# Rows scaled on Pool, turned rows kept in PSUM, norms tile by tile and four banks for the first maxima

## What was changed

The sums of the context rows are taken one round sooner, and Pool scales these rows in place in the preparation. For the context rows of the first batch, ScalarE applies gamma and beta in place in the PSUM bank of the turn, and the low part is taken from there; the bank is given back by VectorE when that is done. The steps N of these rows leave the list. Both norms of the latent rows are taken tile by tile between the Mamba output tiles (g and j the first norm, l and n the second). The two memsets of ones go from VectorE to Pool, behind the norms. The maxima of the first head use four PSUM banks (two of `a_mx`, two of `a_st`), start when the first head's high queries are there, and have the last two key groups between them.

```diff
             pool.wait_ge(rstd_made, 1)
+            for t in range(CTX_T):
+                r = CL if t == CTX_T - 1 else P
+                nc.gpsimd.tensor_scalar(rows[0:r, t], rows[0:r, t], mv[0:r, t, 0:1], rstd[0:r, t:t + 1], ALU.subtract, ALU.mult)
...
-                if i == B:
+                if i == B - 1:
                     context_stats()
                 if i < B:
                     convolve(i, 1)
                     convolve(i, 2)
                 if b >= 0:
                     clip_dt(b)
-                if i == B:
+                if i == B - 1:
                     context_sums()
...
     early = []
-    for i in range(N_CTX + 3):
-        early += ([("N", 0, i)] if i < N_CTX else []) + ([("T", 0, i - 1)] if 0 < i <= N_CTX else [])
-        early += [("U", 0, i - 2)] if 1 < i <= N_CTX + 1 else []
-        early += [("V", 0, i - 3)] if 0 <= i - 3 < V_EARLY else []
-        early += [("K", 0, (i - 4) // 2)] if i in (4, 6, 8) else []
+    for i in range(N_CTX + 1):
+        early += [("T", 0, i)] if i < N_CTX else []
+        early += [("V", 0, i - 1)] if 0 <= i - 1 < V_EARLY else []
+        early += [("K", 0, i // 2 - 1)] if i in (2, 4, 6) else []
     steps = [[] for _ in range(NU + 16)]
     for u in range(NU):
         steps[u].append(("D", 0, u))
@@ -513,16 +515,22 @@
         steps[(q + 1) * 2 * NS + LAG_C].append(("Y", 0, q))
     for i, what in enumerate(early):
         at = i * (NU - 2) // len(early)
-        later = after_out if what[0] in "VK" else after_high if what[0] == "T" else 0
-        steps[at + later].append(what)
+        steps[at + (after_out if what[0] in "VK" else after_high if what[0] == "T" else 0)].append(what)
+        if what[0] == "T":
+            steps[at + after_out].append(("U",) + what[1:])
...
-    made += [("P", 0, t) for t in range(TT)] + [("G", 0, 0), ("J", 0, 0), ("L", 0, 0)]
-    made += [("N", 0, i) for i in range(N_CTX, len(PREP))]
+    for t in range(TT + 2):
+        made += [("P", 0, t), ("g", 0, t)] if t < TT else []
+        made += [("j", 0, t - 1), ("l", 0, t - 1)] if 0 <= t - 1 < TT else []
+        made += [("n", 0, t - 2)] if 0 <= t - 2 < TT else []
     for i in range(N_CTX, len(PREP)):
         made += [("T", 0, i)] + ([("U", 0, i - 1)] if i > N_CTX else [])
-    made += [("U", 0, len(PREP) - 1)]
-    made += [("Q", 0, 0)] + [("K", 0, i) for i in range(3, len(KC))]
-    return made + [("X", 0, i) for i in range(NX)] + [("M", 0, 0)]
+    made += [("U", 0, len(PREP) - 1), ("1", 0, 0), ("Q", 0, 0)]
+    for i in range(NX):
+        made += [("X", 0, i)]
+        made += [("K", 0, 3 + i // 4)] if i in (3, 7) else []
+    return made + [("M", 0, 0)]
...
+        def turned_first(what):
+            t, n, r, col = PREP[what[2]]
+            return ring[:, bank(what)].rearrange("p (k s) -> p k s", k=KD)[:, :, 0:n * r]
...
+        def mx_bank(g, i):
+            return (st if g == 0 and i % 4 >= 2 else mx)[:, i % 2]
...
+            def set_ones():
+                pool.wait_ge(ring_full, AT["P", 0, TT - 1] + 1)
+                pool.wait_ge(rstd_ready, POW["l", 0, TT - 1] + 1)
+                for i in range(2):
+                    s = nc.gpsimd.memset(k_one[i][DH:DH + 1, :].bitcast(F32), 1.0)
+                s.then_inc(ones_set, 1)
+                pool.wait_ge(ones_set, 2)
...
+                elif what[0] == "g":
+                    t = what[2]
+                    nc.gpsimd.tensor_tensor(end_rstd[:, t:t + 1], end_mv[:, t, 1:2], half[:, 0:1], ALU.pow).then_inc(rstd_ready, 1)
+                elif what[0] == "l":
+                    t = CTX_T + what[2]
+                    nc.gpsimd.tensor_tensor(rstd[:, t:t + 1], mv[:, t, 1:2], half[:, 0:1], ALU.pow).then_inc(rstd_ready, 1)
...
+                if c < N_CTX:
+                    made = turned_first(what)
+                    for k in range(KD):
+                        a = nc.scalar.activation(made[:, k], made[:, k], ACT.Identity, bias=gb[:, 1, k:k + 1], scale=gb[:, 0, k:k + 1])
+                    a.then_inc(turned_ready, 1)
+                    act.wait_ge(turned_ready, c + 1)
+                    nc.scalar.activation(kvh[:, :, col:col + n * r], made, ACT.Copy).then_inc(turned_high, 1)
+                    return
...
+                        if g == 0:
+                            a.then_inc(q_first, 1)
...
+            def tile_var(what):
+                kind, b, t = what
+                src = x1_rows(b, t)
+                to_stats, to_mv = (end_stats[:, t], end_mv[:, t]) if kind == "g" else (stats[:, CTX_T + t], mv[:, CTX_T + t])
+                if kind == "g":
+                    wait_evicted(dve, ("P", b, t))
+                step(nc.vector.bn_stats(to_stats, src))
+                step(nc.vector.bn_aggr(to_mv, to_stats))
+                nc.vector.tensor_scalar(to_mv[:, 1:2], to_mv[:, 1:2], EPS, None, ALU.add).then_inc(var_ready, 1)
+            def tile_normal(what):
+                kind, b, t = what
+                row = x1_rows(b, t)
+                if kind == "j":
+                    dve.wait_ge(rstd_ready, POW["g", b, t] + 1)
+                    step(nc.vector.tensor_scalar(row, row, end_mv[:, t, 0:1], end_rstd[:, t:t + 1], ALU.subtract, ALU.mult))
+                else:
+                    dve.wait_ge(rstd_ready, POW["l", b, t] + 1)
+                    nc.vector.tensor_scalar(lat[:, t], row, mv[:, CTX_T + t, 0:1], rstd[:, CTX_T + t:CTX_T + t + 1],
+                                            ALU.subtract, ALU.mult).then_inc(rows_ready, 1)
...
+                    o = nc.vector.tensor_tensor(kvl[:, :, col:col + n * r], turned_first(("T",) + what[1:]),
+                                                kvh[:, :, col:col + n * r].bitcast(F32), ALU.subtract)
+                    o.then_inc(turned_low, 1)
+                    dve.wait_ge(turned_low, c + 1)
+                    dve.sem_inc(ring_free[bank(("T",) + what[1:])], 1)
+                    return
...
-                if i == 0:
+                if i == 0 and g == 0:
+                    pe.wait_ge(q_first, 1)
+                elif i == 0:
                     wait_evicted(pe, ("Q", g // 2, 0))
                 if i % TT == 0:
                     wait_evicted(pe, ("K", g // 2, i // TT))
                 if i == 1 and g > 0:
                     pe.wait_ge(row_done, g)
-                if i >= 2 or g > 0:
+                if g == 0:
+                    if i >= 4:
+                        pe.wait_ge(mx_max, i - 3)
```

More of the change, by code:

```diff
@@ L533 @@
 HIGH = {x: i for i, x in enumerate(x for x in MADE if x[0] in "QK")}
-POW = {x: i for i, x in enumerate(x for x in MADE if x[0] in "EGL" or x[0] == "A" and x[2] == 1)}
+POW = {x: i for i, x in enumerate(x for x in MADE if x[0] in "EGLgl" or x[0] == "A" and x[2] == 1)}
 def attention(nc, ctx_rows, g1, b1, g2, b2, wq, wkv, wo, x1):
@@ L640, in attention @@
         dtu_turned = sem("a_dtu_turned")
+        q_first = sem("a_q_first")
         dbx_dve = sem("a_dbx_dve")
@@ L864, in _ @@
                     make_rstd(what)
+                elif what[0] == "1":
+                    set_ones()
             for g in range(NH):
@@ L884, in turn @@
                 act.wait_ge(ring_full, AT[what] + 1)
-                if c >= 2:
+                if c < N_CTX:
[6 more added lines that the diff above has]
+                    return
+                if c >= N_CTX + 2:
                     act.wait_ge(turned_low, c - 1)
@@ L1055, in gate_first @@
                     nc.vector.tensor_tensor(y[:, c], y[:, c], gate[:, c], ALU.mult).then_inc(gated, 1)
[L1057 to L1060, removed]
             def add_mamba(what):
@@ L1107, in row_max @@
                     c, t = divmod(i, TT)
-                    nc.vector.reduce_max(maxes[:, c, t:t + 1], mx[:, i % 2], AX_X).then_inc(mx_max, 1)
+                    nc.vector.reduce_max(maxes[:, c, t:t + 1], mx_bank(g, i), AX_X).then_inc(mx_max, 1)
                 else:
                     nc.vector.reduce_max(maxes[:, len(KC) - 1, :],
-                                         mx[:, i % 2, 0:TT * KTAIL].rearrange("p (t n) -> p t n", n=KTAIL)[:, :, 0:KL],
+                                         mx_bank(g, i)[:, 0:TT * KTAIL].rearrange("p (t n) -> p t n", n=KTAIL)[:, :, 0:KL],
                                          AX_X).then_inc(mx_max, 1)
@@ L1150, in make @@
                     add_out(what)
+                elif kind in "gl":
+                    tile_var(what)
+                elif kind in "jn":
+                    tile_normal(what)
                 elif kind == "S":
@@ L1179, in _ @@
             for what in BEFORE_DVE:
-                if what == ("L", 0, 0):
-                    set_ones()
                 make(what)
@@ L1201, in turn @@
                 t, n, r, col = PREP[i]
-                pe.wait_ge(rows_ready, b * len(PREP) + i + 1)
+                if b > 0:
+                    pe.wait_ge(rows_ready, TT + (b - 1) * len(PREP) + i + 1)
+                elif i >= N_CTX:
+                    pe.wait_ge(rows_ready, t + n - CTX_T)
```

(4 more changed lines are left out.)

## What the kernel has to compute

```python
# x (4, 512, 256), ctx (4, 1601, 256); all f32, four independent batches
x = layernorm(x + mamba(x))            # conv, silu, softplus, recurrence of 16 states over 512 steps
xn, ln = layer_norm(ctx, g1, b1), layer_norm(x, g2, b2)
kv_input = concatenate([xn, ln], axis=1)          # 2113 rows
q, (k, v) = heads(ln @ Wq), split(kv_input @ Wkv) # 16 heads of 64
out = softmax(q k^T / 8) v
x = layernorm(x + out @ Wout)
x = layernorm(x + moe_ffn(x))          # 8 experts, top 2, and 2 shared ones
```

## The kernel as it stood

| | before |
|---|---|
| median of 3 executions | 3170.88 us (3170.86 to 3171.22) |
| the profiled execution | 3172.66 us, span 3170.9 us |
| TensorE busy | 2959.8 us (93%) |
| VectorE busy | 1973.7 us (62%) |
| ScalarE busy | 1349.4 us (43%) |
| Pool busy | 1062.9 us (34%) |

### Profiler output for the unedited kernel

How to read it: one execution, slowest core, us unless ns; L and a number is a source line. 1 busy time by engine, 2 the same in 40 slices (tenths; PEclk the granted TensorE clock), 3 DMA queues, 4 the chain that set the end, 5 groups by cost and what they waited for, 6 DMA issues and landing times. The chain is left out here.

```text
span 3170.9 us, 33934 instructions
## 1 busy us (share of the span) xinstructions
PE 2959.8 (93%) x11590; PEld 1852.5 (58%) x11590; DVE 1973.7 (62%) x3403; ACT 1349.4 (43%) x2312; POOL 1062.9 (34%) x838
## 2 busy tenths in 40 slices
PE   5757799999999999999999999999999999899997
PEld 2323456565666656566656565666666565676666
DVE  4698577876567777756687776565555554452225
ACT  4643254544354454535454544353443434211121
POOL 3078276654005666710176754000000000102113
PEclk8879699999999999999999999999999999899998
DMA  5343221212121121111221213011010100411112
GB/s 216 129 147 102 68 63 34 62 34 87 31 74 51 34 71 34 51 55 38 67 64 34 57 34 91 13 39 38 14 44 14 37 14 14 166 56 51 52 42 70
DMA packets 71679, 189.84 MB, mean 60 GB/s; under 512 B 8420, under 2 KB 39272, under 8 KB 63448
## 3 DMA queue, kind: packets, MB, share of 16 engines
q1 hardware_dynamic: 67096, 172.08, 18.1%
q0 software_dynamic: 3984, 15.60, 1.5%
q10 hardware_dynamic: 432, 0.01, 0.0%
HBM read 124.59 MB, written 28.44 MB: 48 GB/s over the span
## 5 line engine op out<-in xcount | busy, mean ns | idle before, releaser
L950 ACT ACTIVATE a_carry<-a_st 128x512 f32<-128x512 f32 (+1 forms) x1088 | 649.5, 597 | 1126.6 <-PE a_st L1331 1118.4
L1343 PE MATMUL a_o<-a_carry,a_vals 128*65 128x512 f32 (+1 forms) x2176 | 1113.7, 593 | 0.0
L1108 DVE TENSOR_REDUCE a_maxes<-a_mx 128x1 f32<-128x512 f32 x1024 | 683.2, 686 | 219.8 <-PE a_mx L1259 212.3
L1331 PE MATMUL a_st<-a_q,a_kone 65*128 65x512 f32 (+1 forms) x1088 | 431.8, 397 | 0.0
L847 POOL TENSOR_TENSOR a_shared<-a_shared,a_bc 128x512 f32<-128x512 f32 x192 | 251.6, 1310 | 384.7 <-DVE a_shared L1046 384.7
L1343 PEld LDWEIGHTS a_o<-a_carry,a_vals 128*65 128x65 f32 (+1 forms) x2176 | 284.2, 137 | 103.6 <-issue 1.8
L1330 PE MATMUL a_st<-a_q,a_keven 128*128 128x512 f32 (+1 forms) x544 | 326.0, 599 | 0.7 <-issue 0.7
L1330 PE MATMUL a_st<-a_q,a_kodd 128*128 128x512 f32 (+1 forms) x544 | 314.8, 579 | 0.0
L818 POOL TENSOR_TENSOR a_erstd<-a_emv,a_half 128x4 f32<-128x4 f32 x8 | 8.1, 1014 | 907.5 <-DVE a_emv L1134 907.5
L1259 PE MATMUL a_mx<-a_kodd,a_q 128*128 128x512 f32 x512 | 298.4, 599 | 7.3 <-DVE a_maxes L1108 6.4
L1046 DVE TENSOR_TENSOR_SCAN a_shared<-a_shared 128x512 f32<-128x512 f32 x192 | 289.1, 1508 | 12.7 <-POOL a_shared L836 11.6
(11 more groups left out here) (252 smaller groups left out, 4410.1 us busy)
## 6 DMA issues: line engine op xcount, KB each, us to landing
a_bc<-m_kept_bc SPq DMA_DIRECT2D x48, 512.0 KB, 3.7
a_wt<-a_w_split SPq DMA_DIRECT2D x15, 1536.0 KB, 9.9
a_kone<-a_keven SPq DMA_DIRECT2D x32, 528.5 KB, 4.5
a_kone<-a_kodd SPq DMA_DIRECT2D x32, 528.5 KB, 4.2
e_wall<-in_w_t_dram SPq DMA_DIRECT2D x27, 512.0 KB, 9.7
a_early<-m_kept_bc SPq DMA_DIRECT2D x16, 512.0 KB, 3.7
a_w_split<-a_wt POOLq DMA_DIRECT2D x4, 1536.0 KB, 5.5
a_shared<-in_ctx_dram SPq DMA_DIRECT2D x4, 1536.0 KB
```

Source lines behind the costliest of these rows:

```text
L950: nc.scalar.activation(p_of(s % 4)[0:r], st[0:r, s % 2], ACT.Exp, scale=SCALE).then_inc(exp_done, 1)
L1108: nc.vector.reduce_max(maxes[:, c, t:t + 1], mx[:, i % 2], AX_X).then_inc(mx_max, 1)
L1331: nc.tensor.matmul(st[0:r, s % 2], k_one[g % 2][0:DH + 1, kt * P:kt * P + r], qm[of(g)][0:DH + 1, :], start=False, stop=True).then_inc(st_ ...
L1343: nc.tensor.matmul(ps_o[0:DH + 1, g % 2], vals[0:r, kt * HG + j, :], p_of(s % 4)[0:r], start=(kt == 0), stop=(kt == KT - 1)).then_inc(pv_d ...
```

## Measured

About level: a run takes 0.20% less time than it did.

The changed kernel takes 3165.18 us (median of 20 executions, 3160.47 to 3168.58) against 3171.53 us before (20 executions, 3170.17 to 3174.46), ratio 0.9980, 95% interval 0.9974 to 0.9986. Run once more beside an experiment it took 3163.01 us against 3172.66 us, ratio 0.9969 (0.9958 to 0.9981). By the medians it is 6.4 and 9.7 us faster. The profiled execution of the first set took 3163.01 us.

A forecast was written before the change was run, and what follows sets the result against it. The prediction took the opening, about 369 us before TensorE becomes the limit, as what counts: time removed there comes off the end. 3170.9 + 7.5 - 8.5 - 9 - 1 = 3159.9 us; prediction 3160, range 3152 to 3167 us.

The forecast's parts named there:

- The sums of the context rows, moved a round sooner, cost the preparation: Preparation: context-row statistics move into the round before and 13 scalings go to Pool; a loss of 7.5 us in all.
- The chain: Preparation, the round before the last: VectorE's whole chain, on which ScalarE's Silu and logarithm depend, moves back by 5.4 us.
- The contention with Pool's 13 scalings: Preparation: Pool's scalings run beside VectorE's long operations with both operands in SBUF; estimated at 2 us more.
- The first recurrence gains 8.5 us as Pool becomes the limit: First recurrence, 175 to 312 us: VectorE is freed of about 19 us, Pool's products become the limit; gain 8.5 us.
- The serial stretch gains 9 us: 324.88 to 344.33 us: most norm work hides behind later tiles' products, memsets leave, about 10 us remain; gain 9 us.
- the memsets: Serial stretch: 4 us of memsets leave it, counted within its 9 us gain.
- The early maxima gain 1 us net: First head: maxima start 2.5 us sooner, next batch's loads land some 5 us later relative to the queries; net gain 1 us.
- The sum: Whole kernel: 3170.9 + 7.5 - 8.5 - 9 - 1 = 3159.9 us.

## Looking back

### Why the prediction was right, with one step wrong and three mis-sized

The main cause of the measured outcome is the tile by tile order of the two latent norms. From the gate (VectorE's addition behind the first recurrence) to the first query product the kernel takes 22.7 us (21.0 in a second trace) instead of 31.0. With the norms taken whole again and all else of the change kept, that stretch is 29.6 us and the time can't be told from the kernel before, ratio 0.9994 (0.9985 to 1.0004), where the changed kernel has 0.9980 and 0.9969. With the time of TensorE's Mamba products taken out of the stretch, it is 13.8 us in all six traces with the tiles, 21.0 with the norms whole and 22.2 before: 7.2 of the 8.4 us are the tiles'. The other parts, as they were placed, nearly cancel each other.

- **The sums of the context rows, moved a round sooner, cost the preparation (forecast 7.5 us).** It was 6.6 us. The chain was read rightly: 5.4 us forecast, 5.45 measured as ScalarE's longer wait on the last convolution step. The contention with Pool's 13 scalings was forecast at 2 us and was 0.8: they ran for 21 us, but the four long VectorE operations beside them grew only from 2.29 to at most 2.53 us. The last 0.4 us came from TensorE, whose eight products of the last round took 5.50 us instead of 5.13. With the sums placed in a wait of VectorE in the same round, the preparation took 4.1 us less.
- **The first recurrence gains 8.5 us as Pool becomes the limit.** It was 6.8 and 7.1 us. Pool's wait on scans in its largest group fell from 9.2 to 4.5 us, as said. Over all its products Pool waited 5.5 us less on scans and the products themselves took 2.4 us less (122.1 instead of 124.5), but it waited 1.3 us more on loads (5.3 instead of 4.0); that wait the forecast left out, and it put the rest a little too high. The subtraction for the low part did fall from 1756 to 674 ns, but with the scalings put back on VectorE and the subtraction still reading PSUM, the recurrence took 138.1 us, as before (137.7), and the 13 scalings took 17.8 us instead of 13.1. So the gain needs the scalings off VectorE; what the PSUM operand adds once they are on Pool, no run shows. Pool was also read as 94% busy before, which holds for 200 to 250 us; over 200 to 300 us it is 92%. Together, preparation and recurrence take 189.0 and 188.7 us from the same event, before 189.2: with the sums where the change put them, the move of the scalings to Pool is worth 0.2 to 0.5 us. With the sums in VectorE's wait the two stages took 183.3 us, 6 less than before.
- **The serial stretch gains 9 us.** It was 8.4 and 10.0; 1.7 us of the 10.0 are TensorE's, whose Mamba products took 7.17 us instead of 8.86 there, so the change's own part is 8.4. About 10 us were to remain behind the last Mamba tile; 9.5 did, but that tile's addition came 1.6 us later behind the gate at the same product time, as VectorE was busy with the norms of the tiles before. Mis-sized inside the stretch are the memsets: taken off VectorE (4 us), they run on Pool beside the last scaling of VectorE, which takes 2.09 us instead of 0.40, and that gives 1.7 us back. With the norms whole they stretched four scalings from 1.38 to 4.67 us, and the stretch was only 1.5 us shorter than before the change.
- **The early maxima gain 1 us net.** This step failed: no gain is left. 3.3 and 3.9 us were gained up to the turned maxima and 4.0 and 5.3 lost in the first head, a net loss of 0.8 and 1.4 us. The mechanism was named, since the next batch's loads wait behind the key copy and so behind the last keys, but the loss was put at 1.5 us (2.5 sooner, 1 left), and it was 2.6 to 5.8 us over the first head's 29.5 us before, in the five traces with early maxima and late loads. ScalarE waits 4.1 us on the load at its first decay, and with it the exponentials; VectorE waits 2.7 us on Pool. From the first query product to the second head's turned maxima, those five traces took 52.5 to 55.9 us, where the kernel before took 53.9; with the maxima as before it was 52.8 us, and with the maxima early and the loads issued ahead of the key copy 49.9 us. Counted from the gate, with TensorE's Mamba products in it, it was 77.3 and 76.3 us in the changed kernel, 76.7 with the maxima as before and 73.8 with the loads ahead.

The sum said 11 us; 6.4 and 9.7 us were measured, and the stages to the second head's maxima add up to 7.8 and 9.2 us. That the first median, 3165.2 us, fell inside the range of 3152 to 3167 was in part luck: it lies 1.8 us from the upper end, and the medians of the kernel before differ by 2.9 us between sets of executions (3171.5 to 3174.4). The rest is spread: behind that point, in unchanged code, two traces of the same kernel differ by 3.8 us. What makes that difference stays open.

On the memsets, the Trainium skill ("SBUF — State Buffer", section "SBUF: two separate sides") describes a pair of SBUF ports that GpSimd shares with some VectorE instructions as an exclusive lock: whichever starts first holds it for its whole instruction, and the other blocks. The trace agrees as to the blocking: the scaling, where the ones before it took 0.40 us, ended at 333.54 us, just behind the end of Pool's first memset at 333.38. It doesn't agree as to the order: by the records the scaling had started first, at 331.45 us against 331.53, and it did so by 0.08 or 0.09 us in all seven traces with the memsets on Pool.

### What to carry to other kernels

In a serial stretch, ask what the last tile still needs once it is there; work per tile, taken while the next tiles are made, was worth more here (7.2 us) than the relief of an engine in a stretch where another is nearly as full. What that relief is worth depends on where its cost lands: the move of the scalings brought 0.5 us at most with the sums ahead of work that ScalarE waits for, and 6 us with the sums in a wait. Before moving work "sooner", look at which other engine waits for what stands behind it: 5.45 us of sums were almost free in one round and cost their full length in the round before. When an early start delays a queue's first entry, follow everything queued behind it: here the loads for the next batch took back the whole gain. Before two traces are compared, take the time of unchanged products out of the stage: here it varied by up to 3 us.

### What the runs showed of the hardware that was not expected

- Pool's scaling with two scalars per partition took a median of 1214 ns for 256 elements per partition (1209 to 2578 beside VectorE's work), where VectorE took 345 ns (1.38 us for four); Pool's product of two tensors took about 1270 ns for 512.
- A memset of a single partition (2114 elements) held Pool for 1.85 and 2.00 us, and VectorE's scaling beside the first of them went from 0.40 to 2.09 us.
- One VectorE scaling of 65 rows beside Pool's products took 3952 ns; in the kernel before, the same scaling took 762 ns.
- Pool's power of 13 columns took 3.67 us beside VectorE's convolution, and 2.46 us before.
- TensorE's 32 Mamba products of the first batch took 8.86 us with the granted clock at 0.50 in part of them, and 7.17 us at 1.00, in two traces of the same kernel; over all eight traces they took 7.17 to 10.13 us.
